# Making the hi parts of five weight chunks in two pieces each on ScalarE

## The edit

Chunks 3 to 7 have their hi part made by two ScalarE instructions of 256 columns each, where it was one of 512. The lo parts are cut as before, and TensorE's matmuls keep their order. Since the two parts of a chunk can now have different numbers of pieces, the count to wait for is computed apart for hi and for lo. In chunks 3 to 7 TensorE and VectorE wait for both pieces.

```diff
 HALVED = 3
+HI_HALVED = 8
-def pieces_before(k):
+def lo_before(k):
     return 0 if k == 0 else M1 + 2 * min(k - 1, HALVED - 1) + max(k - HALVED, 0)
-def pieces_through(k):
-    return pieces_before(k + 1)
+def hi_before(k):
+    return 0 if k == 0 else M1 + 2 * min(k - 1, HI_HALVED - 1) + max(k - HI_HALVED, 0)
...
             def fc1_chunk(k):
                 pe.wait_ge(onehot_ready, k + 2)
-                pe.wait_ge(w1_hi_ready, pieces_through(k))
+                pe.wait_ge(w1_hi_ready, hi_before(k + 1))
                 for m in range(M1):
                     fc1_product(m, k, w1_hi, False, False)
-                pe.wait_ge(w1_lo_ready, pieces_through(k))
+                pe.wait_ge(w1_lo_ready, lo_before(k + 1))
...
-            for k in range(HALVED):
+            for k in range(HI_HALVED):
                 act.wait_ge(w1_in[LOAD_OF_CHUNK[k]], 16)
                 for cols in BLOCKWISE if k == 0 else HALVES:
                     nc.scalar.activation(w1_hi[:, k, cols], w1_raw[:, k, cols],
                                          ACT.Copy).then_inc(w1_hi_ready, 1)
-            for k in range(HALVED, CHUNKS):
+            for k in range(HI_HALVED, CHUNKS):
                 act.wait_ge(w1_in[LOAD_OF_CHUNK[k]], 16)
                 nc.scalar.activation(w1_hi[:, k, :], w1_raw[:, k, :],
                                      ACT.Copy).then_inc(w1_hi_ready, 1)
...
             for k in range(HALVED, CHUNKS):
                 make_onehot(k)
-                split_lo(k, slice(0, HD1), w1_in[LOAD_OF_CHUNK[k]], pieces_through(k))
+                split_lo(k, slice(0, HD1), w1_in[LOAD_OF_CHUNK[k]], hi_before(k + 1))
```

More of the change, by code:

```diff
@@ L248, in fc1_halved_chunk @@
                 for h, blocks in enumerate((range(0, M2), range(M2, M1))):
-                    pe.wait_ge(w1_hi_ready, pieces_before(k) + h + 1)
+                    pe.wait_ge(w1_hi_ready, hi_before(k) + h + 1)
                     for m in blocks:
                         fc1_product(m, k, w1_hi, False, False)
-                    pe.wait_ge(w1_lo_ready, pieces_before(k) + h + 1)
+                    pe.wait_ge(w1_lo_ready, lo_before(k) + h + 1)
                     for m in blocks:
@@ L272, in fc1_last_chunks @@
                 pe.wait_ge(onehot_ready, CHUNKS + 1)
-                pe.wait_ge(w1_hi_ready, pieces_through(CHUNKS - 1))
-                pe.wait_ge(w1_lo_ready, pieces_through(CHUNKS - 1))
+                pe.wait_ge(w1_hi_ready, hi_before(CHUNKS))
+                pe.wait_ge(w1_lo_ready, lo_before(CHUNKS))
                 for m in range(M1):
@@ L496, in vector_program @@
                 for h, cols in enumerate(BLOCKWISE if k == 0 else HALVES):
-                    split_lo(k, cols, w1_in[LOAD_OF_CHUNK[k]], pieces_before(k) + h + 1)
+                    split_lo(k, cols, w1_in[LOAD_OF_CHUNK[k]], hi_before(k) + h + 1)
             for k in range(HALVED, CHUNKS):
                 make_onehot(k)
-                split_lo(k, slice(0, HD1), w1_in[LOAD_OF_CHUNK[k]], pieces_through(k))
+                split_lo(k, slice(0, HD1), w1_in[LOAD_OF_CHUNK[k]], hi_before(k + 1))
             fold_batch_norm()
```

## The computation

```python
# B=4096, N=48, C=48, HD1=512, HD2=256, NRD=2; all float32
def _bn(x, g, b, m, v):
    return g * (x - m) * jax.lax.rsqrt(v + EPS) + b

oh = jax.nn.one_hot(z, C, dtype=jnp.float32).reshape(B, N * C)
x = oh @ w1.T + b1                                 # the first layer, K = 2304
x = jax.nn.relu(_bn(x, g1, be1, m1, v1))
x = x @ w2.T + b2
x = jax.nn.relu(_bn(x, g2, be2, m2, v2))
for i in range(NRD):
    r = x
    h = jax.nn.relu(_bn(x @ rw1[i].T + rb1[i], rg1[i], rbe1[i], rm1[i], rv1[i]))
    h = _bn(h @ rw2[i].T + rb2[i], rg2[i], rbe2[i], rm2[i], rv2[i])
    x = jax.nn.relu(h + r)
return (x @ wout.T + bout).reshape(-1)
```

## The kernel as it stood

| what | value |
|---|---|
| median of 3 runs | 63.86 us (63.7 to 63.86) |
| profiled execution, its own time | 63.78 us |
| its span on the slowest core (core 1) | 62.5 us (cores: 61.7 to 62.5) |
| granted TensorE clock, every core | 1.000 |
| busy: PE / DVE / ACT | 59.7 / 29.2 / 27.0 us |
| hi copies of 512 columns (L376), x15 | 9.5 us busy, mean 633 ns |
| hi copies of 128 and 256 columns (L372), x8 | 2.4 us busy, mean 353 ns |
| lo parts (L444), x23 | 12.7 us busy |
| first layer's matmuls (L225) on the chain of waits | 33.79 us, from 5.12 us on |

### Its profile

The page is one execution under the profiler, slowest core; times in us unless marked ns, Lnnn a source line. Parts: engine busy times, 40 slices in busy tenths (PEclk is TensorE's granted clock), DMA queues, the critical chain, the costliest instruction groups (busy, mean ns, idle before and its releaser), DMA issues.

```text
span 62.5 us, 786 instructions; the slowest of 8 cores (61.7 to 62.5 us)
## 1 busy us (share of the span) xinstructions
PE 59.7 (96%) x280; PEld 48.5 (78%) x280; DVE 29.2 (47%) x72; ACT 27.0 (43%) x52; POOL 1.2 (2%) x8
## 2 busy tenths in 40 slices
PE   5999999999999999999999999999999999999980
PEld 1157888888888888888888888888888888888950
DVE  3469899936999699977000000000000054401871
ACT  5427355207564599010000445415066624853851
POOL 6100000000000000000000000000000000000000
DMA  0599999999999997210000000000000000000000
GB/s 0 105 226 227 257 302 220 295 354 289 289 282 348 363 387 298 110 55 18 0 0 0 0 0 0 0 0 0 0 0 10 0 0 0 0 0 0 0 0 1
DMA packets 3353, 6.93 MB, mean 111 GB/s; under 512 B 644, under 2 KB 646, under 8 KB 3222
## 3 DMA queue, kind: packets, MB, share of 16 engines
q1 hardware_dynamic: 3348, 6.89, 37.4%
q10 hardware_dynamic: 2, 0.00, 0.0%
HBM read 6.89 MB, written 0.00 MB: 110 GB/s over the span
## 4 chain that ended last, share of the span: by engine, by line
PE 91%; DMA 3%; ACT 1%; issue 1%; DVE 0%; ACTq 0%
PE fc_ps L225 54%; PE fc_ps L286 14%; PE even_ps L286 11%; PE odd_ps L286 6%; DMA z_rows<-z_t 3%; PE fc_ps L230 2%; PE odd_ps L298 1%; PE fc_ps L298 1%; ACT y_row L412 1%; PE fc_ps L305 1%; PE even_ps L316 1%; PE odd_ps L313 1%; DVE z_exact L490 0%; ACTq L410 0%
## 5 line engine op out<-in xcount | busy, mean ns | idle before, releaser
L225 PE MATMUL fc_ps<-onehot,w_hi 128*128 128x512 f32 x72 | 22.0, 401 | 0.0
L225 PE MATMUL fc_ps<-onehot,w_lo 128*128 128x512 f32 x72 | 21.8, 398 | 0.0
L225 PEld LDWEIGHTS fc_ps<-onehot,w_hi 128*128 128x128 f32 x72 | 13.9, 194 | 3.1
L225 PEld LDWEIGHTS fc_ps<-onehot,w_lo 128*128 128x128 f32 x72 | 13.8, 192 | 3.1
L444 DVE TENSOR_TENSOR w_lo<-w_raw,w_hi 128x512 fp32r<-128x512 f32 (+2 forms) x23 | 12.7, 569 | 2.6 <-ACT w_hi L376 2.2
L512 DVE SCALAR_TENSOR_TENSOR presum<-even_ps,bn_scale,x 128x256 f32<-128x256 f32 x4 | 1.8, 484 | 24.6 <-PE even_ps L286 24.6
L376 ACT ACTIVATE w_hi<-w_raw 128x512 fp32r<-128x512 f32 x15 | 9.5, 633 | 7.4 <-DMA w_raw<-w_t 7.1
L362 ACT ACTIVATE h<-fc_ps,bn_shift,bn_scale 128x512 f32<-128x512 f32 x4 | 3.1, 779 | 9.2 <-PE fc_ps L225 9.2
L436 DVE TENSOR_SCALAR onehot<-z_wide,cats 128x512 fp32r<-128x512 int32 x12 | 5.7, 479 | 0.1
L405 ACT ACTIVATE x<-presum,bn_shift 128x256 f32<-128x256 f32 (+1 forms) x8 | 3.5, 480 | 3.2 <-DVE presum L512 3.2
L372 ACT ACTIVATE w_hi<-w_raw 128x128 fp32r<-128x128 f32 (+1 forms) x8 | 2.4, 353 | 3.5 <-DMA w_raw<-w_t 3.5
(11 more groups left out here) (58 smaller groups left out, 34.4 us busy)
## 6 DMA issues: line engine op xcount, KB each, us to landing
w_raw<-w_t SPq DMA_DIRECT2D x18, 256.0 KB, 9.3
dense_w<-dense_t SPq DMA_DIRECT2D x1, 1536.0 KB, 12.1
z_wide<-z_t SPq DMA_DIRECT2D x2, 256.0 KB, 9.0
vectors<-bn_vectors SPq DMA_DIRECT2D x1, 35.0 KB, 9.8
z_rows<-z_t SPq DMA_DIRECT2D x1, 32.0 KB, 2.1
wout<-wout_t SPq DMA_DIRECT2D x1, 1.0 KB, 9.3
bout_sb<-bout SPq DMA_DIRECT2D x1, 0.0 KB
y<-y_row SPq DMA_DIRECT2D x1, 0.5 KB
```

The source lines that it names most:

```text
L225: return nc.tensor.matmul(fc1_ps[m][:, :], w[:, k, cols], onehot[:, k % SLOTS, :], start=first, stop=last)
```

## Timing with the edit

Slower: a run takes 2.2% more time than it did.

The changed kernel takes 65.05 us (median of 6 runs, 64.87 to 65.58), the kernel before 63.78 us in the same session (63.59 to 63.87): a ratio of 1.0216, with a 95% interval of 1.0186 to 1.0247. It is slower by 1.27 us, outside the predicted range.

What follows compares the result with a forecast made beforehand. The prediction took TensorE to be the bound where the change acts, with its first layer 33.79 of 62.5 us. Its terms summed to 0 + 0 = 0 us on the path, giving 63.84 us, range 63.62 to 64.06.

Steps and rivals of the forecast that it cites:

- No wait for a hi or lo part ends last in the first layer: First layer, slowest core: TensorE waits for another engine only once, 0.2 us for the spread of z, long before chunk 3.
- Halving makes a chunk's hi part 0.10 us later, and there is room for it: ScalarE, chunks 3 to 7: two pieces take 0.73 us against 0.63 for one; margins of 2.3 us absorb it.
- The sum on the path is 0 us: Whole kernel: the change adds 0 + 0 = 0 us to the path, leaving only the scatter of the runs.
- The strongest way to slower: First chunks, slowest core: ScalarE's first pieces start later, one more 0.2 us wait, 64.05 us; chance of slower 0.11.

## Afterwards

### Why the prediction was wrong

The main cause of the measured loss is a fetch of ScalarE's own program. With five more instructions in it, the block of 8 KB that used to be fetched 1.3 us after the last store had been issued is fetched while ScalarE does its last activations and issues that store. ScalarE begins its last activations, which make rows of y, 0.32 us later and takes 1.48 us in place of 0.46 to issue the store, and the kernel ends on that store. With five tiny activations added to the kernel before, and no piece cut, it took 65.02 us; with the change and 20 further instructions, which move the fetch to 35.9 us, it took 63.58 us against 63.76 of the kernel before in the same session.

- *No wait for a hi or lo part ends last in the first layer.* Right. TensorE's only wait for another engine is still the 0.2 us for z, and the first layer takes 33.82 us against 33.79.
- *Halving makes a chunk's hi part 0.10 us later, and there is room for it.* Right. The pair takes 0.72 to 0.73 us; chunk 6's lo part was complete 1.77 us ahead of its use, where the forecast had 2.3, since loads came later in that run (ScalarE idled 2.95 us for chunk 6's load, where it was 2.55).
- *The sum on the path is 0 us, so 63.84 us.* Wrong, and this is the step that failed. It priced the five instructions only where they stand, and took the rest of ScalarE's program as unmoved. The term that was left out measures 0.32 + 1.02 = 1.34 us in the profile, and 1.27 us in the times. (That the forecast says 63.84 beside a median of 63.86, and 64.05 and 63.65 for 0.2 us either way, are slips of a hundredth or two that change nothing.)
- *The strongest way to slower is the longer ScalarE program, placed otherwise, at its thin margin in the first chunks, 0.2 us.* The length was the right suspect, looked for at the wrong end. The thin place is the last instruction, where nothing hides a stop: the loss was six times that size.

The trace of the kernel before held a warning: the packet of instruction queue 14 at 62.5 to 63.0 us, only 1.3 us behind the last store's issue. No row of it could tell how many instructions away that was; the runs say that two more instructions are free (63.84 us, against 63.81 of the kernel before in that session) and four are not (65.21 us).

On such fetches the Trainium skill, page "Runtime: NRT & Kernel Launch", section "Instruction fetch mechanics", says that an engine's sequencer drives its own DMA queue to bring the next block while it runs the current one, and that crossing a boundary costs one tail bump, "mostly hidden". The fetch at 35.9 us, in the kernel with 20 further instructions, agrees: the activations around it start 1.29 and 1.38 us apart, where it is 1.31 and 1.37 without it. The fetch in the tail doesn't: it cost 1.3 us, where every microsecond of ScalarE is the kernel's. The section gives blocks of 16 KiB; the packet measured here on ScalarE's queue is 8 KB (16 GB/s over 0.5 us), and the measurement decides.

What stays open is what ScalarE does in the 1.34 us. The packet starts between 61.4 and 61.5 us and takes 0.36, and the store's issue goes on until 63.02, 1.2 us behind it. That distance is 1.12 to 1.32 us in all 24 cores of the kernels with four and five more instructions, while the issue itself takes 1.44 to 2.08 us. So the end of the issue goes with the arrival of the block; why 1.2 us pass in between no run tells. Whether the step lies at three or at four instructions wasn't tried, nor what sets the time of the earlier packet of the same queue at 21.6 to 26.7 us, which five instructions more ahead of it did not move forward, and the 0.2 us that one more instruction cost (63.99 us against 63.76) is unexplained.

### What to carry to other kernels

An instruction added to an engine moves all that follow it in its program. Before calling an addition free, look in the trace for the packets of the instruction queues: where one lies shortly behind an engine's last critical instructions, a few more instructions can pull it into them, and here, where ScalarE issued the last store, that was worth 1.3 us of 64. A change that comes out slower with its own stage untouched should be tried with as many tiny instructions in place of its own, and with some twenty more; if only the count matters, the idea is not refuted, and fewer instructions (two more in place of five) or a fetch moved to an idle stretch gives the time back. The last store can also be taken off the engine that stops: with SyncE issuing it the loss fell from 1.27 to 0.49 us.

### What the runs showed of the hardware that was not expected

- With a fetch of ScalarE's program, one packet of 8 KB that took 0.36 us, in the tail, ScalarE's last work took 1.34 to 1.39 us longer; with the fetch at 35.9 us, in a wait of 0.5 us, nothing was lost.
- The issue of the store ended 1.12 to 1.32 us after that packet in all 24 profiled cores of the kernels with four and five more instructions.
- The stop moves with the program: with four more instructions it lay wholly in the store's issue (1.85 us in place of 0.46), with five more it began ahead of ScalarE's last activations (0.32 us) and the issue took 1.48 us.
- The whole effect is a step: 63.84 us with two more instructions, 65.21 us with four, 65.05 us with five, and 63.58 us with 25.
